# Score masks and their identity in a 32-bit type, and the scaling of means moved into the centring

## What was changed

The memsets of the two stacks write 32-bit words in place of 16-bit elements (`TWO_ONES` is the word that holds two 16-bit ones). The sums of the tokens are no longer scaled in an operation of their own: the centring multiplies them by -1/D and adds the token. The mask and its identity are kept in the projections' type.

```diff
+TWO_ONES = float(np.array([0x3F803F80], np.uint32).view(np.float32)[0])
...
-            nc.gpsimd.memset(qs[:, :], 0.0).then_inc(zeroed, 1)
-            nc.gpsimd.memset(ks[:, :], 1.0).then_inc(zeroed, 1)
+            nc.gpsimd.memset(qs[:, :].bitcast(F32), 0.0).then_inc(zeroed, 1)
+            nc.gpsimd.memset(ks[:, :].bitcast(F32), TWO_ONES).then_inc(zeroed, 1)
...
             dve.wait_ge(ln, 1)
-            nc.vector.tensor_scalar(mean[:, :], mean[:, :], 1.0 / D, None, ALU.mult).then_inc(ln, 1)
+            nc.vector.scalar_tensor_tensor(xc[:, :, :], bc(mean), -1.0 / D, xtok[:, :, :], ALU.mult, ALU.add).then_inc(ln, 1)
             dve.wait_ge(ln, 2)
-            nc.vector.tensor_tensor(xc[:, :, :], xtok[:, :, :], bc(mean), ALU.subtract).then_inc(ln, 1)
+            nc.vector.tensor_tensor(sq[:, :, :], xc[:, :, :], xc[:, :, :], ALU.mult).then_inc(ln, 1)
             dve.wait_ge(ln, 3)
-            nc.vector.tensor_tensor(sq[:, :, :], xc[:, :, :], xc[:, :, :], ALU.mult).then_inc(ln, 1)
-            dve.wait_ge(ln, 4)
             nc.vector.tensor_reduce(var[:, :], sq[:, :, :], axis=AX.X, op=ALU.add).then_inc(ln, 1)
...
-            act.wait_ge(ln, 5)
+            act.wait_ge(ln, 4)
...
-        mask = sb("mask", [P, 2, NB, KB], BF16)
-        identb = sb("identb", [P, P], BF16)
+        mask = sb("mask", [P, 2, NB, KB], F32R)
+        identb = sb("identb", [P, P], F32R)
```

## The computation

```python
xn = _layernorm(x, axis=-1)
x = x + attn(xn, w_q, w_k, w_v, w_o) + ffn(xn, Wqkv, q_scale, ...)     # ffn is a stack of 6 layers

def _layernorm(x, axis=-1, eps=1e-05):
    m = jnp.mean(x, axis=axis, keepdims=True)
    v = jnp.var(x, axis=axis, keepdims=True)
    return (x - m) / jnp.sqrt(v + eps)

# attn: 16 heads of 8, rotary, softmax over all keys, causal mask applied to the coefficients
# each layer of ffn, first part: local attention in windows of 32, 16 heads of 64
mask = (it < jb) | (it > jb + w) | (jb == -1)
sim = jnp.einsum('bhwie,bhwje->bhwij', bq, bk2) * QK_SCALE
sim = jnp.where(mask, -jnp.finfo(sim.dtype).max, sim)
attn = jax.nn.softmax(sim, -1)
# second part: layer norm, two products with a gelu gate, a product back
```

## The kernel as it stood

| | before |
|---|---|
| time, median of 3 runs | 927.53 us (921.25 to 939.16) |
| the profiled execution: its time, its span | 927.03 us, 925.5 us |
| spans of the eight cores | 902.8 to 925.5 us |
| TensorE busy | 769.3 us (83%) |
| VectorE busy | 624.1 us (67%) |
| ScalarE busy | 585.2 us (63%) |
| GpSimd busy | 358.0 us (39%) |
| chain that ended last: TensorE, SyncE's queue, VectorE, DMA | 33%, 13%, 8%, 6% |

### Profiler output for the unedited kernel

The page is one execution under the profiler, slowest core; times in us unless marked ns, Lnnn a source line. Parts: engine busy times, 40 slices in busy tenths (PEclk is TensorE's granted clock), DMA queues, the critical chain, the costliest instruction groups (busy, mean ns, idle before and its releaser), DMA issues.

```text
span 925.5 us, 32130 instructions; the slowest of 8 cores (902.8 to 925.5 us)
## 1 busy us (share of the span) xinstructions
PE 769.3 (83%) x11036; PEld 460.9 (50%) x11036; DVE 624.1 (67%) x993; ACT 585.2 (63%) x1231; POOL 358.0 (39%) x328
## 2 busy tenths in 40 slices
PE   0526889897678989999999988989899989999984
PEld 0300223232245656666666656666566656666652
DVE  7547747671167767877777777777677767777752
ACT  0120456556667767777878677777877778777832
POOL 9200213122254545445443445425354344534320
PEclk9955799999979989999999999999999999999996
DMA  3054202020046564545654465545654365544410
GB/s 91 7 102 58 69 2 75 3 68 17 1 141 182 152 180 133 153 124 163 196 146 131 127 181 157 148 122 156 178 158 129 105 174 159 143 133 126 135 45 14
DMA packets 80277, 105.99 MB, mean 115 GB/s; under 512 B 14040, under 2 KB 55912, under 8 KB 79864
## 3 DMA queue, kind: packets, MB, share of 16 engines
q1 hardware_dynamic: 80120, 103.93, 40.8%
HBM read 24.32 MB, written 1.71 MB: 28 GB/s over the span
## 4 chain that ended last, share of the span: by engine, by line
PE 33%; SPq 13%; issue 8%; DVE 8%; DMA 6%; ACT 4%; POOL 1%; DVEq 0%; ACTq 0%; POOLq 0%
SPq L724 6%; PE pqk L1160 5%; DMA swp<-raw 5%; PE pqk L1168 4%; PE pout L1230 4%; PE py L1240 4%; PE pscore L1184 3%; PE pqk L1248 3%; SPq L715 2%; PE pturn L1200 2%; PE px L1263 1%; DVE rot L872 1%; DVE xa L935 1%; PE pturn L1263 1%; DMA rinv<-rinvc 1%
## 5 line engine op out<-in xcount | busy, mean ns | idle before, releaser
L819 POOL TENSOR_TENSOR prob<-prob,rec 128x320 f32<-128x320 f32 x96 | 92.1, 960 | 287.9 <-DVE rec L904 283.3
L815 POOL TENSOR_TENSOR rot<-rot,swp 128x640 f32<-128x640 f32 x96 | 154.2, 1607 | 51.2 <-DVE swp L872 51.2
L429 ACT ACTIVATE a_work<-a_pS 128x640 f32<-128x640 f32 x128 | 88.3, 704 | 105.9 <-PE a_pS L481 103.8
L872 DVE TENSOR_TENSOR rot<-raw,table 128x640 f32<-128x640 f32 x96 | 116.8, 1216 | 8.3 <-ACT raw L1032 7.9
L872 DVE TENSOR_TENSOR swp<-swp,table 128x640 f32<-128x640 f32 x96 | 82.5, 860 | 54.0 <-DMA swp<-raw 53.5
L1055 ACT ACTIVATE probt<-pturn 128x384 f32<-128x384 f32 x96 | 47.2, 492 | 96.6 <-PE pturn L1200 96.4
L376 DVE TENSOR_REDUCE a_halfmax<-a_pG 128x1 f32<-128x512 f32 x120 | 79.4, 687 | 40.0 <-PE a_pG L462 38.4
L310 POOL TENSOR_TENSOR a_diag<-a_work,a_misc 128x128 f32<-128x128 f32 x80 | 36.4, 455 | 174.0 <-ACT a_work L429 170.7
L881 DVE SCALAR_TENSOR_TENSOR qkn<-rinv,rot 128x640 f32<-128x640 f32 x96 | 78.6, 818 | 22.6 <-DMA rinv<-rinvc 15.9
L1230 PEld LDWEIGHTS pout<-probt,vals_past 64*64 64x64 f32 x1152 | 61.4, 135 | 59.2 <-issue 59.2
L1230 PE MATMUL pout<-probt,vals_past 64*64 64x32 f32 x1152 | 75.0, 223 | 15.2 <-ACT probt L1055 15.2
(11 more groups left out here) (164 smaller groups left out, 1808.7 us busy)
## 6 DMA issues: line engine op xcount, KB each, us to landing
swp<-raw SPq DMA_DIRECT2D x192, 160.0 KB, 2.3
rinv<-rinvc SPq DMA_DIRECT2D x384, 80.0 KB, 2.3
vals_past<-vals_own SPq DMA_DIRECT2D x24, 384.0 KB, 4.6
raw_w<-in_w_qk SPq DMA_DIRECT2D x24, 256.0 KB, 3.5
raw_w<-in_w_v SPq DMA_DIRECT2D x12, 256.0 KB, 3.5
wo<-in_w_oB SPq DMA_DIRECT2D x24, 128.0 KB, 2.5
vals_past<-vals_own SPq DMA_DIRECT2D x24, 128.0 KB, 2.4
w<-in_w SPq DMA_DIRECT2D x6, 384.0 KB, 3.4
```

Source lines behind the costliest of these rows:

```text
L429: nc.scalar.activation(prob[:, n % NPROB, :].rearrange("p (c n) -> p c n", c=C), chunks((pS0, pS1)[n % 2]), ACT.Exp, scale=SCALE_A).then_i ...
L815: nc.gpsimd.tensor_tensor(rot[:, u % 2, :, :], rot[:, u % 2, :, :], swp[:, u % 2, :, :], ALU.add).then_inc(rotated, 1)
L819: nc.gpsimd.tensor_tensor(prob[:, u % 2, 0:NB, :], prob[:, u % 2, 0:NB, :], rec[:, u % 2, :].rearrange("p (b o) -> p b o", o=1).broadcast_ ...
L872: nc.vector.tensor_tensor(dst[:, u % 2, :, :], src[:, u % 2, :, :], table[:, which:4:2, cols], ALU.mult).then_inc(done, 1)
```

## On the chip

New time over old: 0.9942, so faster.

| | before | after |
|---|---|---|
| time, median of 18 runs each | 926.67 us (912.28 to 939.16) | 914.21 us (910.71 to 928.63) |
| the comparison's ratio | | 0.9942, 95% interval 0.9914 to 0.9969 |
| the profiled execution: its time, its span | 927.03 us, 925.5 us | 912.01 us, 910.5 us |
| spans of the eight cores in it | 902.8 to 925.5 us | 903.0 to 910.5 us |
| VectorE, GpSimd busy | 624.1, 358.0 us | 609.8, 348.1 us |

The two lines at the top differ (914.21 / 926.67 is 0.9866) because the comparison leaves out, as disturbed, runs more than 1.5% above the fastest of their kernel, and most of the long runs of before, whose cause is the subject here, fall under that.

A forecast was written before the change was run, and what follows sets the result against it. The prediction took one chain at the first attention's start, from token sums to projections, as what everything hangs on. It summed 927.5 - 17.2 - 2 = 908 us, range 898 to 918.

The forecast's parts named there:

- 17.2 us off the chain: Start of the first attention: without the small scaling operation, centring begins near 6.5 us instead of 23.61, saving 17.2 us.
- the small operation waits for GpSimd's fills: First attention's start: the 17.07 us of the scaling of the means is a wait for GpSimd's fills.
- nothing later absorbs the start: After the first attention's start: the rest of the stage and all layers follow from it, so the gain stays whole.
- the fills pay by element, and are off the chain once the small operation is gone: GpSimd's stack fills: price goes by element, halving the count saves 11 us of GpSimd, by then off the chain.
- a wait of a microsecond or two: Copy behind the transposition: could wait a microsecond or two, as the fills now end near 16.5 us.
- The 2 us in the layers: Mask multiply to first score: 0.24 us step falls to 0.15, at most 9 us over 96, counted as 2 us.
- The slower outcome that was named: Layers: mask multiply at the four-byte output projection's price adds 24 us, for 934 us; chance of slower 0.02.
- The first term: First attention's start: 17.2 us saved by removing the small scaling operation before centring.
- the second: Layers: 2 us saved at the step from mask multiply to first score.

## Afterwards

### Why the prediction was right on the wait and wrong on what it is worth

**The main cause.** The change removes a wait that, run by run, made one core or another late. Before, each core's scaling of the means (128x8 values) waited for the fill that GpSimd was in. Mostly it got in between the first and the second fill and ended at 9.8 us; sometimes the second fill went first, the scaling ended at 23.5 us, and that core ran some 14 us late to the end. The time is that of the slowest of eight cores, so one miss is enough. In 31 runs of before whose spans were recorded core by core, 28 had no core at a mean clock of 0.925 or less; in 20 of the 28 a core stood more than 9 us above the median core of its run, in 17 more than 11 us. After the change the 9 us were passed in one of 16 such runs (9.8 us) and the 11 us in none. In these 28 and 16 runs the medians are 926.2 and 914.1 us. The mean of the median core's span fell from 911.0 to 907.5 us, the distance of the slowest core above it from 12.2 to 4.9 us. So some 7 us of the gain come from the late core and 3.5 us from the usual one. The medians of all runs fell from 926.67 to 914.21 us, or 12.5 us.

**The step that failed: "17.2 us off the chain".** The prediction took the whole wait of 17.07 us that the profiled core showed as the gain in the kernel's time, as if every core paid it in every run. That core was the slowest of the eight because of this very wait. On the seven others the same instruction took 0.52 to 3.50 us, and their normalised tokens came from 14.6 us, against 11.1 to 13.9 after: 0.7 to 3.5 us to be had there. The spans, 902.8 to 914.5 us beside one of 925.5 at a like clock (0.941 to 0.952, and 0.943), gave the hint. With GpSimd only held between its fills until the means were scaled, and nothing else changed, the kernel took 916.3 us (911.8 to 921.0) where the kernel before took 926.3 beside it, and no core stood more than 9.8 us above the median core in 10 runs: the largest part of the gain, without any of the change.

**That the small operation waits for GpSimd's fills** was right. With the fills alone made shorter, by writing 32-bit words, the operation ended at 12.4 us on all eight cores, where the second fill then ends. The Trainium skill, "SBUF — State Buffer", section "Who interferes with whom", puts it down to a port pair that VectorE in its two-port modes, which a scaling can enter, and GpSimd hold one at a time for a whole instruction; an operation with two inputs meets only GpSimd instructions that read. The trace agrees: the fused centring took 1.23 us in the middle of a fill. No run here shows the ports themselves. By the same section of the Trainium skill, whoever issues first gets the pair; here an operation listed as started before the second fill was passed over by it on one core of eight, and in the profile with the masks alone widened on two, one of which was passed over by the third fill too.

**That nothing later absorbs the start** held. With the fused centring held on all cores until both fills were done, tokens were normalised 13.7 us later than on a usual core, the first mask product came 14.0 us later, and the kernel took 928.5 us.

**That the fills pay by element, and are off the chain once the small operation is gone,** held: 8.63 and 13.76 us became 4.37 and 6.93, yet with the centring's part alone, and the fills as long as before, the kernel took 914.7 us, as with the whole change. The copy behind the transposition, for which a wait of a microsecond or two was feared, ran in 1.23 us at 14.48 us, beside a fill that lasted until 15.84; it reads PSUM.

**The 2 us in the layers** did not come. The step from the mask product to the first score was read as longer because of the change of type; it stayed at 0.24 us with the wide type, so the type is not what makes it. Where the mask product did not follow closely on the product before it, the step even grew, to 0.30 us or more (in all 134 such units of the eight cores; before, in 19 of 154). The weight load went from 96 to 187 ns, and the layers took 620.9 us from first to last mask product before and after. The slower outcome that was named, the wide product at the price of a four-byte projection (0.494 us), did not occur: the median product took 308 ns against 310.

**The sum.** 908 us was forecast, 19.5 us below the kernel before; 914.2 was measured, 12.5 us below, and within 2%. The first term stood at 17.2 us and was worth 11.6 (926.3 to 914.7 us with the centring alone), the second at 2 us and was worth nothing that the traces show. That 914.2 us lies inside the stated range of 898 to 918 is luck in so far as the first term held for the late core alone: such a core stood in most runs of before, which the prediction did not know.

### What to carry to other kernels

Before a long wait in the profile of the slowest core is priced, look up the same instruction on the other cores: if it is long on one core only, that core may be the slowest because of it, as here, and the change is then worth about the distance between the slowest core and the usual one, not the wait. A metric that takes the slowest of eight cores turns a rare miss on a core into the usual time. A single added wait that fixed the order was worth 10 us here, most of what the rewrite gave.

### What was not expected of the hardware

- A VectorE operation that waits for a GpSimd fill is not sure of its turn when the fill ends. In the profiles of the kernel before and of the one with the masks alone, it got in at the first gap on 13 of 16 cores; one of the other three missed the second gap too (end at 26.96 us). At 13 of 16, all eight cores get in in 19% of runs (an estimate, 0.8125 to the eighth power); of the 28 runs, 8 had no core more than 9 us late and 11 none more than 11 us.
- The wait is listed as busy time: VectorE's 624.1 us fell to 609.8, and 17.07 us of the former are one operation on 8 values in each partition.
